# Graph layers in one kernel: other places for two fetched steps, another source for late one-hots, and a 6272 KB load in two parts

**Trace summary.** The page is one execution under the profiler, slowest core; times in us unless marked ns, Lnnn a source line. Parts: engine busy times, 40 slices in busy tenths (PEclk is TensorE's granted clock), DMA queues, the critical chain, the costliest instruction groups (busy, mean ns, idle before and its releaser), DMA issues.

```text
span 6477.2 us, 156321 instructions
## 1 busy us (share of the span) xinstructions
PE 5172.6 (80%) x24117; PEld 4021.1 (62%) x24117; DVE 5348.0 (83%) x11689; ACT 1027.8 (16%) x3839; POOL 4646.2 (72%) x4925
## 2 busy tenths in 40 slices
PE   4677777578888888888887888886888887777777
PEld 3677776456666666666665666665666665655665
DVE  6777777868888888888887888886988888888888
ACT  3777777410000010000010000000000001000001
POOL 3777777357777767777777777776777776777776
PEclk7988999699999999999999999998999999999999
DMA  5444444143333343333343333345333334333334
GB/s 152 117 117 117 117 114 113 54 144 109 109 109 108 108 133 111 110 110 109 109 142 108 110 110 109 109 127 152 110 110 109 109 109 139 110 110 110 109 109 139
DMA packets 354303, 746.69 MB, mean 115 GB/s; under 512 B 101963, under 2 KB 198018, under 8 KB 353570
## 3 DMA queue, kind: packets, MB, share of 16 engines
q0 software_dynamic: 233136, 640.34, 35.0%
q1 hardware_dynamic: 68420, 58.67, 2.9%
q10 hardware_dynamic: 52014, 40.69, 2.0%
HBM read 686.35 MB, written 52.95 MB: 114 GB/s over the span
## 4 chain that ended last, share of the span: by engine, by line
PE 18%; issue 16%; POOL 10%; DVE 9%; DMA 5%; DVEq 4%; SPq 1%; ACT 0%; POOLq 0%; ACTq 0%
PE psum L1157 17%; POOL RING L445 10%; DMA RING<-y_table,gidx 5%; DVE onehot L773 3%; DVE BOTH L908 3%; DVE RING L908 3%; DVEq L908 1%; DVEq L244 1%; DVEq L773 1%; PE psum L1168 1%; SPq L283 1%; DMA BOTH<-in_src 0%; DVEq L901 0%; DVE tileT L926 0%; DVE BOTH L941 0%
## 5 line engine op out<-in xcount | busy, mean ns | idle before, releaser
L445 POOL DMA_INDIRECT RING<-y_table,gidx x4025 | 3806.6, 946 | 1382.5 <-issue 1051.5
L1157 PE MATMUL psum<-RING,onehot 128*128 128x256 f32 x16120 | 3918.6, 391 | 875.7 <-DVE onehot L773 318.3
L1157 PEld LDWEIGHTS psum<-RING,onehot 128*128 128x128 f32 x16120 | 2902.6, 190 | 1862.5 <-DVE onehot L773 1213.8
L773 DVE TENSOR_SCALAR onehot<-psum,loc 128x256 f32<-128x256 f32 x4160 | 1977.2, 475 | 276.0 <-PE psum L1157 221.4
L908 DVE TENSOR_TENSOR BOTH<-BOTH,psum 128x512 f32 x2496 | 1687.7, 676 | 284.5 <-PE psum L1157 282.5
L908 DVE TENSOR_TENSOR RING<-RING,psum 128x512 f32 x1664 | 1124.8, 676 | 182.6 <-PE psum L1157 179.0
L426 POOL DMA_INDIRECT RING<-att_table,gidx x832 | 790.9, 951 | 347.1 <-issue 230.6
L1065 PE MATMUL psum<-onehot,RING 128*87 128x128 f32 x4992 | 699.1, 300 | 189.2 <-DVE onehot L776 80.1
L496 ACT ACTIVATE RING<-RING 128x64 f32<-128x64 f32 x3264 | 781.5, 337 | 0.2
L1065 PEld LDWEIGHTS psum<-onehot,RING 128*87 128x87 f32 x4992 | 632.5, 173 | 238.4 <-DVE onehot L776 99.2
L810 DVE TENSOR_TENSOR BOTH<-BOTH,psum 87x384 f32 x832 | 457.4, 550 | 156.3 <-PE psum L1065 151.1
(11 more groups left out here) (175 smaller groups left out, 1344.6 us busy)
## 6 DMA issues: line engine op xcount, KB each, us to landing
horner<-y_table ACTq DMA_DIRECT2D x8320, 1.0 KB
wA<-y_table SPq DMA_DIRECT2D x8320, 1.0 KB
RING<-y_table,gidx POOLq DMA_INDIRECT x4025
y_table<-ybuf ACTq DMA_DIRECT2D x196, 128.0 KB
RING<-att_table,gidx POOLq DMA_INDIRECT x832
y_table<-ybuf SPq DMA_DIRECT2D x49, 128.0 KB
res_table<-RING SPq DMA_DIRECT2D x1, 6272.0 KB, 23.7
BOTH<-res_table SPq DMA_DIRECT2D x1, 6272.0 KB, 29.5
```

The lines of the kernel that those rows point to most:

```text
L445: pool.indirect_dma_start(rows[:, t % BODY, :], None, table, bass.IndirectOffsetOnAxis(ap=gidx[:, t:t + 1], axis=0)).then_inc(rows_landed[ ...
L773: nc.vector.tensor_scalar(onehot[:, slot, :], columns, loc[:, col], None, ALU.is_equal).then_inc(onehot_ready, 1)
L1157: last = nc.tensor.matmul(agg[:, s, w * D:(w + 1) * D], onehot[:, s, w * P:(w + 1) * P], fetch[who][:, b, :] if who else rows[:, h * GROUP ...
```

**Old kernel.**

| what | value |
|---|---|
| median of 3 executions | 6477.27 us (6477.01 to 6477.62) |
| profiled execution, own time | 6479.06 us |
| its span | 6477.2 us |
| mean granted TensorE clock | 0.964 of full speed |
| GpSimd busy | 4646.2 us (72%) |
| VectorE busy | 5348.0 us (83%) |
| TensorE matmul busy | 5172.6 us (80%) |
| GpSimd gathers of the layers (line 445) | 4025, 946 ns each; 1051.5 us of "issue" ahead of 3446 of them |
| VectorE one-hot from PSUM (line 773) | 4160, 475 ns each |
| VectorE add to the sums (line 908) | 4160, 676 ns each |
| SyncE row fetches (line 283) | 8320 DMAs of 1.0 KB |
| load of the residual | 1 DMA of 6272.0 KB, 29.5 us to landing |

**Computes.**

```python
for k in range(5):
    agg = jax.ops.segment_sum(x[row] * norm, col, num_segments=n)
    x = x @ W0[k].T + agg @ W1[k].T
```

**Patch.** Three things change. In the last group of a layer (steps 768 to 831) the two steps with fetched rows are its 25th and 29th (24 and 28 from 0) and no longer its 57th and 61st; GpSimd gathers the latter two itself. In the last three bodies of every layer VectorE makes the one-hots from the copy of the column numbers in SBUF (`iota_free`) instead of that in PSUM (`iota_ps`). And the load ahead of the fourth layer brings 7 of 49 tiles (896 KB); the other 42 are issued after the 128 DMAs of SyncE's first fetch of that layer, and VectorE waits for them at body 10.

```diff
+SHIFT = 2 * BODY
+QUICK = 3
...
+    def own_step(who, g):
+        last = isinstance(g, int) and g == FETCHES - 1
+        return (OWN_SP if who == "sp" else OWN_ACT) - (SHIFT if last else 0)
...
-        with engine.Fori(0, FETCHES // 2 - 1) as i:
+        def pair(i, behind=None):
             for b in range(2):
                 rows_of(2 * i + b, b, i + (so_far[b] + 1))
                 load_indices(2 * i + b + 2, b)
+                if behind and b == 0:
+                    behind()
+        if behind_first:
+            pair(0, behind_first)
+        with engine.Fori(1 if behind_first else 0, FETCHES // 2 - 1) as i:
+            pair(i)
...
+            def load_res(part):
+                first, end = ((0, U), (U, NT))[part]
+                sp.dma_start(SUMS[(LAYERS - 1) % 2][:, first:end, :], res_table[first * P:end * P, :].rearrange("(n p) f -> p n f", p=P)).then_inc(res_in[part], 16)
...
-                    sp.dma_start(SUMS[(LAYERS - 1) % 2][:, 0:NT, :], res_table.rearrange("(n p) f -> p n f", p=P)).then_inc(res_in, 16)
-                fetch_layer(sp, "sp", mybir.EngineType.SP, k)
+                    load_res(0)
+                fetch_layer(sp, "sp", mybir.EngineType.SP, k, (lambda: load_res(1)) if k == LAYERS - 1 else None)
...
-                        if t % APART in (OWN_SP, OWN_ACT) or t == EMPTY:
+                        if t % APART in (own_step("sp", t // APART), own_step("act", t // APART)) or t == EMPTY:
                             continue
...
-                make_onehot((s + AHEAD) % BANKS, bass.ds(i * BODY + s + AHEAD, 1))
+                make_onehot((s + AHEAD) % BANKS, bass.ds(i * BODY + s + AHEAD, 1), columns)
...
+                first = LATE + U if k == LAYERS - 1 else LATE
+                if k == LAYERS - 1:
+                    with dve.Fori(LATE, first) as i:
+                        sum_body(k, i, add_layer(now), dense(i))
+                    dve.wait_ge(res_in[1], 16)
+                with dve.Fori(first, BODIES - QUICK) as i:
+                    sum_body(k, i, add_layer(now), dense(i))
+                with dve.Fori(BODIES - QUICK, BODIES) as i:
+                    sum_body(k, i, add_layer(now), dense(i), iota_free[:])
...
-                own_at = {OWN_SP: "sp", OWN_ACT: "act"}
+                own_at = {own_step("sp", g): "sp", own_step("act", g): "act"}
```

More of the change, by code:

```diff
@@ L221, in program @@
     x0_now, term_ps, first_term, term_done = S("x0_now"), S("term_ps"), S("first_term"), S("term_done")
-    res_sent, res_in = S("res_sent"), S("res_in")
+    res_sent, res_in = S("res_sent"), [S("res_in0"), S("res_in1")]
     out_ready, out_sent = S("out_ready"), S("out_sent")
@@ L263, in all_tiles, with fetch_layer @@
         body(PAIRS, U)
-    def fetch_layer(engine, who, etype, k):
+    def own_step(who, g):
+        last = isinstance(g, int) and g == FETCHES - 1
+        return (OWN_SP if who == "sp" else OWN_ACT) - (SHIFT if last else 0)
+    def fetch_layer(engine, who, etype, k, behind_first=None):
         own = OWN_SP if who == "sp" else OWN_ACT
@@ L271, in load_indices @@
         def load_indices(g, b):
-            engine.dma_start(indices[who][:, b, :], src[bass.ds((g * APART + own) * P, P)].rearrange("(p e) -> p e", p=1)).then_inc(indices_in[who][b], 16)
+            engine.dma_start(indices[who][:, b, :], src[bass.ds((g * APART + own_step(who, g)) * P, P)].rearrange("(p e) -> p e", p=1)).then_inc(indices_in[who][b], 16)
         def rows_of(g, b, loads):
@@ L894, in _, with step @@
             nc.vector.memset(lastadd[:, NT - 1:NT], STEPS).then_inc(last_ready, 1)
-            def step(q, i, s, n, add):
+            def step(q, i, s, n, add, columns):
                 T = (q * BODIES + i) * BODY + s
                 dve.wait_ge(step_summed, T + AHEAD + 1)
-                make_onehot((s + AHEAD) % BANKS, bass.ds(i * BODY + s + AHEAD, 1))
+                make_onehot((s + AHEAD) % BANKS, bass.ds(i * BODY + s + AHEAD, 1), columns)
                 dve.wait_ge(step_summed, T + 1 + CREDIT)
@@ L910, in add_layer, with sum_body @@
                 return add
-            def sum_body(q, i, add, between=None):
+            def sum_body(q, i, add, between=None, columns=iota_ps):
                 for s, n in enumerate(step_tiles(mybir.EngineType.DVE, i)):
-                    step(q, i, s, n, add)
+                    step(q, i, s, n, add, columns)
                     if between and s % GROUP == 0:
@@ L951, in layer, with dense @@
                 if k == LAYERS - 1:
-                    dve.wait_ge(res_in, 16)
-                with dve.Fori(LATE, BODIES) as i:
-                    sum_body(k, i, add_layer(now), (lambda h: stage_x0(i) if h == 1 else take_term(i) if h == RING_GROUPS else None) if k < LAYERS else None)
+                    dve.wait_ge(res_in[0], 16)
+                def dense(i):
+                    return (lambda h: stage_x0(i) if h == 1 else take_term(i) if h == RING_GROUPS else None) if k < LAYERS else None
+                first = LATE + U if k == LAYERS - 1 else LATE
[7 more added lines that the diff above has]
+                    sum_body(k, i, add_layer(now), dense(i), iota_free[:])
             for k in range(1, LAYERS + 1):
@@ L1132, in landings @@
                     return ((k - 1) * FETCHES + g) * 64 + (16 * (j + 1) - 16 * empty)
-                return ((k - 1) * FETCHES + g) * 48 + 16 * (j + 1)
+                missed = j > (own_step("sp", g) // BODY)
+                return ((k - 1) * FETCHES + g) * 48 + (16 * j if missed else 16 * (j + 1))
             def layer_body(k, group, j, dense, by_step=False):
```

**Forecast.** GpSimd's gathers were taken to set the pace, losing time only where its ring is full and between layers. 6477 - 14 (load) + 3 (contention) - 12 (layer ends) = 6454 us, range 6442 to 6466 us.

**After the run.** The kernel needs nearly the same time, 0.36% less.

The changed kernel takes 6454.96 us (median of 7 executions, 6454.42 to 6456.91) against 6477.62 us (6477.01 to 6479.75) of the kernel before: 22.7 us less, a ratio of 0.9964 with a 95% interval of 0.9955 to 0.9973. The profiled execution's span is 6454.8 us, against 6477.2 us.

A forecast was written before the change was run, and what follows sets the result against it.

The forecast's parts named there:

- The load ahead of the fourth layer: Fourth layer's start: with 896 KB ahead instead of 6272, SyncE's fetch ends before TensorE wants it; 14 us back.
- The 3 us for contention: Fourth layer: the remaining 5376 KB run against gathers under way, GpSimd's 16-slot lead swallows most; 3 us charged.
- The ends of the layers: Tail of each layer: 15 gathers in the last body and shorter one-hots save 2.4 us, five times: 12 us.
- Two readings: TensorE at the group's 61st step three microseconds after GpSimd's last gather ended; a layer lasting 1010 to 1030 us.
- The way to the other side: Load fills the ring twice by some 15 us, SBUF one-hots slow gathers (24 us): about 6490 us; slower 0.04.
- the rival: SBUF one-hots slow the gathers of three bodies a layer by 0.1 us each, 24 us; slower 0.04.

**Why the prediction was right, and where its steps were not.**

Forecast were 6454 us (6442 to 6466); measured are 6454.96 us, against 6477.62 us before. The main cause of the gain is that GpSimd, which issues a gather every 1.25 us and sets the pace (805 of them are 1006 of the 1019 us of an undisturbed layer), stands still for less: 13.0 us less inside the fourth layer and 13.1 us less at the five ends of layers, minus 2.7 us that the first layer loses inside.

*The load ahead of the fourth layer: forecast 14 us back, less 3 us for the load's contention with the gathers; measured 13.0 us.* With the load in two parts alone the kernel was 12.1 us faster, and GpSimd's stretch inside the fourth layer went from 1020.2 to 1007.1 us. The mechanism is settled by a size between: with 3584 KB ahead of the fetch instead of 896, TensorE waited 6.2 us for the fetched rows and GpSimd 2.3 us for a free slot, against 17.8 and 14.0 us with 6272 KB; with 896 KB TensorE did not wait for them, and GpSimd for 0.7 us at most. SyncE's queue delayed the fetch by the time of the load ahead of it: its row fetches began at 4431, 4443 and 4455 us with 896, 3584 and 6272 KB ahead, while those of ScalarE, which has a queue of its own, began at 4426 us beside the full load. Of a wait at this step some 4 us (17.8 - 14.0 and 6.2 - 2.3) were absorbed by GpSimd's lead in the ring, and the rest reached GpSimd. The fetch was expected to be delayed by some 5 us with 896 KB ahead, by the rate of 29.04 us for seven times as much, which is 4.1 us; from the issue of the index load to the first row fetch it was 5.8 us, which changed nothing.

*The 3 us for contention were wrong.* They leaned on a wait of TensorE for gathered rows, 15.1 us at the start of the fourth layer, that was put down to the load. Most of it is simply the boundary: with the load in two parts alone, 896 KB ahead, the longest wait there is 11.6 us, and in the kernel before at the start of the third layer, where nothing is loaded, 11.5 us. The load explains at most 3.5 us of it. Moved behind the fetch, its 5376 KB held TensorE up once, for 5.5 us, and GpSimd not at all. That wait was longer than the 4 us above, but it ended at 4495.6 us, 6.7 us before TensorE came to the fetched step; how much of it was made up by then is open. During that load the traffic of the core's DMA engines went from about 110 to about 350 GB/s. The Trainium skill, "SBUF — State Buffer", section "A bandwidth-pool intuition that's wrong (but worth ruling out)", gives about 358 GB/s for HBM to one core. The trace agrees, with 346 to 359 GB/s in slices of 2.75 us here and at most 363 GB/s under the whole load of before.

*The ends of the layers: forecast five times 2.4 us, measured 4.1, 2.2, 2.2, 2.9 and 1.8 us.* The size is right, but for reasons that were only half seen.

- The forecast gave nearly all of it to the place of the two fetched steps, with GpSimd's 15 gathers in the last body instead of 13, and next to nothing to the shorter one-hots. With the place alone the five ends gain 10.4 us, with the one-hots alone 5.8 us (the kernel 7.2 and 6.2 us faster). One-hots from SBUF take 370 ns instead of about 480, and VectorE's step 0.91 us instead of 0.99, over all the steps that it has still to work off when GpSimd's last gather ends.
- Nothing was forecast for ScalarE. The two parts make VectorE's last add come 4.0 us sooner after GpSimd's last gather (5.6 us instead of 9.6, second layer), and ScalarE, which scales and sends a finished tile each 1.6 us, then had no slack left: the next gather follows that add after 4.1 to 5.1 us, no longer 3.2. With ScalarE's loop over the finished tiles written out in the changed kernel the gap was 3.2 us at all four inner ends and the kernel 27.7 us faster than before, not 22.7; the same edit on the kernel before moved it by 1.1 us within its spread.
- Nothing was forecast for the inside of the first layer, where GpSimd now stands still once for 3.2 us. It does so with the place of the fetched steps alone (3.4 us), and not with the load or the one-hots alone. In that layer each body has two dense terms, and GpSimd found the ring full for 0.7 to 1.5 us once in every group before as well; the fetched steps of the last two groups now lie 32 steps apart instead of 64, so its lead grows twice in quick succession. That last step is argued from the timeline and was not tried by itself.

That the total came out within 1 us is luck, because misses cancelled: forecast were 11 + 12 = 23 us, and the two spans show 13.0 + 13.1 - 2.7 = 23.4, less 1.0 of small shifts elsewhere (0.6 us ahead of the first gather and 0.5 us inside the other layers), which are the 22.4 us between the spans. The contention that did not come (2 us more than the net forecast) and the ends (1.1 us more) paid for the first layer.

*Two readings were off without moving the sum.* TensorE was said to be at the 61st step of the group three microseconds after the end of GpSimd's last gather; 5448.63 us is 4.1 us after that end (5443.59 + 0.95). A layer was said to last 1010 to 1030 us; from first gather to first gather it was 1019 to 1043 us.

*The way to the other side did not occur.* It held that the load would fill the ring twice and that one-hots from SBUF would slow the gathers by 0.1 us each. The ring did not fill. A gather takes 946 ns before and after, and 948 ns among the SBUF one-hots of the second layer's end, at an unchanged pace of 1.25 us. The Trainium skill, "SBUF — State Buffer", section "Who interferes with whom", says that a `tensor_scalar` can enter a mode that takes the port pair it shares with GpSimd and lock GpSimd out for its duration. By that rule the gathers could have suffered, which would have made the rival real. This trace shows nothing of the kind: they lose 2 ns. Whether these one-hots enter that mode was not tested.

**What to carry to other kernels.**

When a producer runs ahead of its consumers through a ring, price a late input by what the producer's lead cannot absorb, not by the wait of the consumer: here 17.8 us of waiting cost 14.0, 6.2 us cost 2.3, and 5.5 us at another step cost nothing. Before a wait at a boundary is put down to what happens to run beside it, look at the same boundary elsewhere. And when the tail behind the bottleneck is shortened, list every engine of the tail with its own pace, since the next one in the row (here ScalarE, 1.6 us a tile) takes its part of the gain.

**What the runs showed of the hardware.**

- A loop on ScalarE costs 0.3 us a tile over the same instructions written out (1.9 and 1.6 us; for the 42 tiles of the loop an estimated 12 us a layer).
- A DMA queued behind a large one can stop the engine that issues it: behind the 5376 KB load one of SyncE's next 1 KB fetches took 13.9 us to issue, where the others take 0.22 us, and SyncE's two index loads took 0.6, 7.8 and 20.2 us to issue behind 896, 3584 and 6272 KB. The fetch behind the 5376 KB had time enough, and nothing waited for it.
- One-hots of 128 x 256 float32 take 475 to 481 ns with the column numbers in PSUM and 370 ns with them in SBUF.
